# A new order on every engine, new banks and eight slots of exponentials in a fused attention and FP4 feed-forward layer

## The chip, the cores and the metric

The kernel runs on all 8 cores of one Trainium2 chip, each core on one of the 8 batch entries, with no exchange between cores. The time is that of the slowest core, in device microseconds.

## The reference, cut to what matters

```python
# per core: x is [512, 128]; 16 heads of width 8
x = x + attn(layernorm(x))      # causal softmax(q k^T / sqrt(8)) v, then Wo
x = x + ffn(layernorm(x))
# ffn: y = down(silu(gate(x)) * up(x)), widths 128 -> 352 -> 128; each linear is
def fp4_linear(x, w): return fp4_quant_dequant(x) @ fp4_quant_dequant(w).T
# fp4_quant_dequant, per block of 16: scale = max(max|x| / 6, 1e-12);
#   round |x / scale| to 0, 0.5, 1, 1.5, 2, 3, 4, 6; times sign and scale
```

## The kernel before

The 512 rows are 4 tiles of 128 (index i, 0 to 3), in two halves of 256 (index f). Heads are taken in 4 groups g of 4. There is no planner at run time: the table ORDER holds, for each engine, a written list of steps, each with its indices, and each engine works through its list strictly in order, waiting on semaphores ahead of a step. A step that waits holds up everything behind it in the same list. BANK gives the PSUM bank or banks (0 to 7) of each step's output; `claim` makes TensorE wait, before it writes a bank, until the step that used that bank last has been read out. The output DMAs are issued by SyncE (OUT.i), the input DMAs at the start.

The steps, by the names of the lists:
- XT0.f transposes the normalised x, XD0.f copies it out; PQ.f.side projects Q (side 0) and K (side 1) in float32; HI.f.side drains the product rounded to fp32r on ScalarE, LW.f.side takes the exact remainder on VectorE; RP4.f places both parts into four stacks of 32 rows, LO.f.g drains stack g (on ScalarE or VectorE, as listed). V.f projects values, VD.f drains them (four small copies).
- S4.i.g0 computes a set of causally masked scores of tile i, in two halves (ap 0 and 1), each over two banks. M.i.ap.g0 is the maximum over each row of one half (VectorE, from PSUM): 512 columns in tile 0, 1024 in tile 1, 768 in tile 2, 1024 in tile 3. SH.i.gh splits the negated maxima in two parts (two small operations, L348 and L350), T.i.gh transposes them, TD.i.gh drains them.
- E.i.ap.g0, or E4.i.g0 for both halves, computes the scores again, transposed, with the maxima subtracted inside the product; X.i.ap.g0 is the exponential on ScalarE into one of PT_SLOTS slots; PV.i.g multiplies by the values. A slot is free again when the PV steps that read it are done. WIDE is 2 for tiles 0 and 1 (two groups in a set), 1 for tiles 2 and 3.
- OD drains, OT transposes, NO normalises (L670, L672), ONT and OND transpose and drain, OA and OP add x and project into a bank, AD (L678, L680) and CE (L685) are the second layer norm, RS.i (L515, L517) its reciprocal root on GpSimd.
- The x chain of a tile is x_absmax, x_scale, x_inverse, x_nudged, x_quotient, x_binade (a mask), x_rounder (an addition), x_rounded, x_rest, x_quantised; then XT, XTD, gate G, up U, SI on ScalarE, GT and HM on VectorE, the same chain for h, HT, HTD, DA and DN (down), YD. Where `_rounded` is on VectorE, the step `_rounder` is left out, since the addition is done in the same instruction. The weights have a chain w_ of their own, in three parts of 384 columns (0 gate, 1 up, 2 down), then WT and W. Each chain step waits for the one before it by a semaphore of its tile.
- B.n.width is n filler matmuls into a bank that is about to be written over; they compute nothing that is used.

Names in the trace: L782 filler, L712 mask, L732 score, L745 and L753 the two parts of E, L889 PV, L899 OT, L923 XT, L930 gate and up, L660 M, L564 X, L524 any drain on ScalarE.

## Time and profile before

| | us |
|---|---|
| median of 3 runs (lowest, highest) | 89.69 (89.63, 89.85) |
| the profiled execution's own time | 89.77 |
| its span, slowest core (core 0) | 88.0 |
| spans of the other cores | 85.9 to 87.8 |
| TensorE, VectorE, ScalarE, GpSimd busy | 75.9, 63.1, 42.3, 34.6 |

The span runs from the first to the last instruction of the core; the execution's time has 1.77 us more around it. All trace times are of core 0. Busy times of an engine are sums of its instructions; on TensorE a matmul's record includes its way through the array, so that the start of the next record says better how long a step occupies the engine.

### The profile page before, as it was taken

Reading aid. Unit: us, or ns where it says so; the run is one execution under the profiler, and the core shown is the slowest. Engines: PE = TensorE matmul, PEld = TensorE weight load, DVE = VectorE, ACT = ScalarE, POOL = GpSimd, SP = SyncE. Lnnn points to the kernel's source line nnn. Section 1 sums busy time; section 2 is a strip of 40 time slices with the busy share of each in tenths; the row PEclk is TensorE's granted clock in tenths of the full one; section 3 lists DMA queues with packets and bytes.
Section 4 is the critical chain, followed back from the end, with each engine's and each line's share of the span. In section 5 each row is a group of like instructions: output and inputs, shape, how many; then the busy total and the mean of one; then the engine's idle time right before and its main releaser. Section 6 shows DMA issues by size and latency. Waiting matters only on the chain.

```text
span 88.0 us, 2432 instructions; the slowest of 8 cores (85.9 to 88.0 us)
## 1 busy us (share of the span) xinstructions
PE 75.9 (86%) x944; PEld 54.6 (62%) x944; DVE 63.1 (72%) x140; ACT 42.3 (48%) x79; POOL 34.6 (39%) x86
## 2 busy tenths in 40 slices
PE   0697999589999999999989999999999978677660
PEld 0234885456766677777767866756976767446440
DVE  5754577996784997889955669587955986868900
ACT  6701348010645585641587675588959823033021
POOL 6972000030304699994102387205569873000000
PEclk9999999999999999999999999999999999999999
DMA  1584000000000000000000000000000000000000
GB/s 31 150 164 161 0 0 0 0 0 7 4 0 4 7 0 0 0 7 0 0 0 7 0 7 4 0 0 7 0 0 7 0 0 30 30 0 7 30 0 30
DMA packets 1563, 1.53 MB, mean 17 GB/s; under 512 B 144, under 2 KB 1424, under 8 KB 1552
## 3 DMA queue, kind: packets, MB, share of 16 engines
q1 hardware_dynamic: 1552, 1.38, 5.9%
q8 instruction: 8, 0.13, 0.6%
q14 instruction: 3, 0.02, 0.1%
HBM read 1.11 MB, written 0.26 MB: 16 GB/s over the span
## 4 chain that ended last, share of the span: by engine, by line
PE 63%; DVE 15%; POOL 11%; issue 4%; ACT 3%; POOLq 1%; DVEq 0%
PE ps L782 11%; PE ps L712 9%; PE ps L889 7%; PE ps L745 6%; PE ps L732 6%; PE ps L753 5%; PE ps L798 3%; PE ps L930 3%; POOL h_sum L373 2%; DVE h_binade L369 2%; PE ps L851 2%; POOL h_quotient L367 2%; PE ps L822 2%; PE ps L917 2%; DVE h_binade L371 1%
## 5 line engine op out<-in xcount | busy, mean ns | idle before, releaser
L564 ACT ACTIVATE pt<-ps 128x1024 f32<-128x1024 f32 (+2 forms) x24 | 20.8, 882 | 12.8 <-PE ps L753 12.8
L660 DVE TENSOR_REDUCE negmax<-ps 128x2 f32<-128x768 f32 (+3 forms) x24 | 24.0, 1042 | 4.0 <-PE ps L732 3.8
L782 PE MATMUL ps<-identb 128*128 128x256 bf16 (+1 forms) x75 | 13.9, 317 | 3.9 <-POOL maskt L475 3.0
L782 PEld LDWEIGHTS ps<-identb 128*128 128x128 bf16 x75 | 6.9, 103 | 8.6 <-issue 3.0
L889 PE MATMUL ps<-pt,vaug 128*32 128x128 f32 x320 | 11.0, 276 | 0.2
L889 PEld LDWEIGHTS ps<-pt,vaug 128*32 128x32 f32 x320 | 8.1, 109 | 2.2 <-issue 1.7
L348 POOL CAST shift<-negmax 128x8 fp32r<-128x8 f32 x8 | 1.5, 192 | 17.2 <-DVE negmax L660 17.2
L753 PE MATMUL ps<-stk 32*128 32x128 f32 x160 | 7.9, 257 | 0.0
L753 PEld LDWEIGHTS ps<-stk 32*128 32x128 f32 x160 | 7.7, 186 | 0.2
L745 PE MATMUL ps<-shT,sel 4*128 4x128 f32 (+3 forms) x64 | 7.6, 390 | 0.0
L712 PE MATMUL ps<-maskb,identb 128*128 128x128 bf16 (+1 forms) x48 | 5.7, 237 | 0.9 <-DVE negmax L660 0.9
L712 PE MATMUL ps<-maskt,identb 128*128 128x128 bf16 (+1 forms) x48 | 6.3, 238 | 0.0
L732 PE MATMUL ps<-stk 32*128 32x256 f32 (+3 forms) x64 | 5.7, 389 | 0.0
L524 ACT ACTIVATE shT<-ps 128x128 fp32r<-128x128 f32 x8 | 2.2, 277 | 7.2 <-PE ps L851 7.2
L745 PEld LDWEIGHTS ps<-shT,sel 4*128 4x128 f32 x64 | 3.9, 182 | 2.5 <-issue 1.7
L953 PE MATMUL ps<-wdT,hqT 128*128 128x128 f32 x24 | 3.6, 288 | 1.5 <-ACT hqT L524 1.5
L515 POOL TENSOR_SCALAR yveps<-ymv 128x1 f32<-128x1 f32 x4 | 0.8, 192 | 10.4 <-DVE ymv L680 10.4
L712 PEld LDWEIGHTS ps<-maskb,identb 128*128 128x128 bf16 x48 | 3.6, 100 | 1.8 <-DVE negmax L660 1.0
L712 PEld LDWEIGHTS ps<-maskt,identb 128*128 128x128 bf16 x48 | 3.5, 97 | 1.7 <-issue 1.0
L953 PEld LDWEIGHTS ps<-wdT,hqT 128*128 128x128 f32 x24 | 3.0, 191 | 2.2 <-ACT hqT L524 2.2
L798 PE MATMUL ps<-xnT,wa 128*128 128x256 f32 x8 | 3.9, 606 | 0.6 <-ACT xnT L524 0.6
L524 ACT ACTIVATE hqT<-ps 128x384 f32<-128x384 f32 x4 | 2.0, 491 | 4.2 <-PE ps L938 4.1
(130 smaller groups left out, 142.6 us busy)
## 6 DMA issues: line engine op xcount, KB each, us to landing
wraw<-w_ffn SPq DMA_DIRECT2D x1, 576.0 KB, 5.7
xs<-x SPq DMA_DIRECT2D x2, 128.0 KB, 2.8
wa<-w_attn SPq DMA_DIRECT2D x2, 128.0 KB, 3.5
out<-ys SPq DMA_DIRECT2D x4, 64.0 KB, 1.5
```

Source lines behind the costliest of these rows:

```text
L524: return nc.scalar.activation(dst, src, ACT.Copy)
L564: nc.scalar.activation(pt[:, slot(i, g0), 2 * ap:2 * ap + 2, 0:w], ps[:, b0:b1 + 1:b1 - b0, 0:w], ACT.Exp, scale=SCALE).then_inc(e_done, 1)
L660: nc.vector.tensor_reduce(negmax[:, i, 2 * ap:2 * ap + 2, g0:g0 + n], ps[:, b0:b1 + 1:b1 - b0, 0:n * w].rearrange("p b (n w) -> p b n w", ...
L712: nc.tensor.matmul(ps[:, b, 0:n * w].rearrange("p (n w) -> p n w", n=n)[:, :, w - P:w], identb[:, :], mask[:, :].unsqueeze(1).to_broadcast ...
L732: mm = nc.tensor.matmul(ps[:, b, gl * w:(gl + 1) * w], stk[r:r + VW, 0, g0 + gl, i * P:(i + 1) * P], stk[r:r + VW, 1, g0 + gl, 0:w], start ...
L745: nc.tensor.matmul(ps[:, b, gl * w:(gl + 1) * w].rearrange("p (j q) -> p j q", q=P), sel[r:r + 4, (g0 + gl) % 2, :], shT[r:r + 4, i, g0 // ...
L753: mm = nc.tensor.matmul(ps[:, b, o:o + P], stk[r:r + VW, 1, g0 + gl, j * P:(j + 1) * P], stk[r:r + VW, 0, g0 + gl, i * P:(i + 1) * P], sta ...
L782: nc.tensor.matmul(dst, identb[:, :], identb[:, :].unsqueeze(1).to_broadcast([P, width // P, P]), start=first, stop=True, skip_group_check ...
L798: nc.tensor.matmul(ps[:, b, 0:HS], wa[:, side, :], xnT[:, HS * f:HS * (f + 1)], start=True, stop=True).then_inc(projected, 1)
L889: last = nc.tensor.matmul(ps[VW * a:VW * (a + 1), b, g // PAIR * P:(g // PAIR + 1) * P], vaug[:, j, G * g + a, :], pt[:, slot(i, g0), a, o ...
L930: nc.tensor.matmul(ps[:, b, 0:F], xqT[:, i, :], (wgT if name == "G" else wuT)[:, 0:F], start=True, stop=True).then_inc(chain[i], 1)
L953: last = nc.tensor.matmul(ps[:, b, 0:D], hqT[:, i, f * P:(f + 1) * P], wdT[:, f, :], start=False, stop=(f == FT - 1), skip_group_check=True)
```

## The change

The lists of TensorE, ScalarE, VectorE and GpSimd get another order, with 41 instead of 66 fillers of 256 columns; the banks are assigned anew; exponentials get eight slots in place of six. Some steps change engine: LO.0.3 and LO.1.1, LO.1.3 go to ScalarE and LO.1.0 to VectorE; the shift split SH.3.1, w_rest.0, w_quantised.1, x_quotient.0, x_quotient.2, x_quantised.1, x_quantised.2 and h_quantised.1 go from GpSimd to VectorE; w_rounder.2 goes from ScalarE to VectorE; x_quantised.3 and h_quantised.2 go from VectorE to GpSimd. A new step XS (an exponential of one bank) is defined and stands in no list; E banks are released each by its own count. The most of the bank table is left out here.

```diff
--- before.py
+++ after.py
@@ -53,66 +53,66 @@
 
 
 WIDE = (2, 2, 1, 1)
-PT_SLOTS = 6
+PT_SLOTS = 8
 SILU = (2, 3)
 
 KEPT = (3,)
 
 ORDER = {
     "pe":
-        "B.9.512 XT0.0 PQ.0.0 PQ.0.1 XT0.1 V.0 PQ.1.0 V.1 RP4.0 PQ.1.1 B.1.256 S4.1.0 B.3.256 S4.0.2 S4.1.2 B.6.256 "
-        "T.0.1 B.1.256 S4.0.0 B.2.256 E.0.0.2 B.1.256 E.0.1.2 RP4.1 PV.0.3 PV.0.2 T.0.0 S4.2.0 B.5.256 E.0.0.0 E.0.1.0 "
-        "S4.2.2 PV.0.0 PV.0.1 T.1.1 T.1.0 B.2.256 E.1.1.0 S4.2.3 B.5.256 E.1.1.2 S4.3.0 B.2.256 WT.2 E.1.0.0 B.3.256 "
-        "S4.2.1 B.2.256 E.1.0.2 B.1.256 S4.3.1 PV.1.0 PV.1.2 PV.1.3 T.2.0 S4.3.3 WT.0 T.2.1 PV.1.1 T.3.0 E4.2.3 OT.1 "
-        "OA.1 OT.0 B.3.256 ONT.1 E4.2.2 OP.1 ONT.0 PV.2.3 E4.2.0 OA.0 OP.0 WT.1 PV.2.2 E4.2.1 PV.2.0 S4.3.2 XT.1 "
-        "PV.2.1 G.1 E4.3.0 OT.2 OA.2 U.1 ONT.2 T.3.1 XT.0 OP.2 E4.3.3 G.0 U.0 E4.3.1 PV.3.3 PV.3.0 E4.3.2 DA.1 XT.2 "
-        "PV.3.1 G.2 U.2 PV.3.2 HT.1 DA.0 OT.3 OA.3 DN.1 ONT.3 HT.0 OP.3 DN.0 DA.2 B.13.256 XT.3 G.3 U.3 HT.2 DN.2 "
-        "B.16.256 HT.3 DN.3 ",
+        "B.9.512 XT0.0 PQ.0.0 PQ.0.1 XT0.1 V.0 RP4.0 PQ.1.1 S4.0.0 B.2.256 S4.0.2 S4.1.0 T.0.0 PQ.1.0 E.0.1.0 T.0.1 "
+        "E.0.0.0 RP4.1 S4.1.2 B.3.256 E.0.1.2 S4.3.0 E.0.0.2 T.1.0 B.4.256 T.1.1 S4.2.0 E.1.1.2 B.6.256 E.1.1.0 S4.2.2 "
+        "B.4.256 E.1.0.0 B.4.256 E.1.0.2 B.1.256 S4.2.3 PV.0.2 PV.0.3 PV.0.0 PV.1.1 S4.3.1 PV.1.0 PV.1.3 T.2.1 PV.0.1 "
+        "PV.1.2 S4.2.1 E4.2.3 OT.1 B.1.256 OT.0 S4.3.3 T.2.0 ONT.0 V.1 ONT.1 OA.0 OP.0 E4.2.2 T.3.0 OA.1 B.1.256 OP.1 "
+        "B.1.256 E4.2.1 B.5.256 E4.3.1 B.1.256 E4.2.0 PV.2.1 WT.1 PV.2.2 S4.3.2 WT.0 PV.2.0 XT.0 PV.2.3 E4.3.0 XT.1 "
+        "OT.2 G.0 U.0 ONT.2 T.3.1 OA.2 OP.2 G.1 U.1 E4.3.3 E4.3.2 PV.3.1 PV.3.0 PV.3.3 PV.3.2 XT.2 WT.2 OT.3 OA.3 DA.1 "
+        "ONT.3 OP.3 HT.1 G.2 DA.0 DN.1 U.2 B.1.256 HT.0 XT.3 G.3 U.3 DN.0 B.4.256 HT.2 DA.2 DN.2 B.2.256 HT.3 B.1.256 "
+        "DN.3 ",
     "act":
-        "XD0.0 HI.0.0 XD0.1 HI.0.1 HI.1.0 VD.1 VD.0 LO.0.0 HI.1.1 LO.0.2 TD.0.1 X.0.0.2 X.0.1.2 LO.1.0 LO.1.2 TD.0.0 "
-        "X.0.0.0 X.0.1.0 TD.1.0 OD.0 TD.1.1 w_rounder.2 w_rounder.1 X.1.1.0 w_rounder.0 X.1.1.2 W.2 X.1.0.0 X.1.0.2 "
-        "TD.2.0 W.0 TD.2.1 OD.1 TD.3.0 X.2.0.3 X.2.1.3 OND.1 X.2.1.2 OND.0 X.2.0.2 X.2.1.0 W.1 X.2.0.0 X.2.1.1 X.2.0.1 "
-        "XTD.1 OD.2 SI.1 X.3.1.0 OND.2 TD.3.1 XTD.0 X.3.0.0 X.3.0.3 X.3.1.3 SI.0 X.3.1.1 X.3.0.1 X.3.0.2 XTD.2 X.3.1.2 "
-        "SI.2 OD.3 HTD.1 YD.1 OND.3 HTD.0 YD.0 XTD.3 SI.3 HTD.2 YD.2 HTD.3 YD.3 ",
+        "XD0.0 HI.0.0 HI.0.1 VD.0 XD0.1 LO.0.0 LO.0.2 HI.1.1 LO.0.3 TD.0.0 HI.1.0 X.0.1.0 TD.0.1 X.0.0.0 LO.1.1 LO.1.2 "
+        "LO.1.3 X.0.1.2 X.0.0.2 TD.1.1 TD.1.0 X.1.1.2 X.1.1.0 X.1.0.0 w_rounder.0 X.1.0.2 TD.2.1 OD.0 OD.1 X.2.1.3 "
+        "X.2.0.3 OND.0 TD.2.0 OND.1 VD.1 w_rounder.1 X.2.0.2 X.2.1.2 TD.3.0 X.2.0.1 X.2.1.1 X.3.0.1 X.3.1.1 X.2.0.0 "
+        "X.2.1.0 W.0 W.1 XTD.0 OD.2 X.3.1.0 SI.0 XTD.1 OND.2 X.3.0.0 TD.3.1 SI.1 X.3.0.3 X.3.1.3 X.3.1.2 X.3.0.2 OD.3 "
+        "OND.3 XTD.2 W.2 HTD.1 SI.2 YD.1 XTD.3 HTD.0 SI.3 YD.0 HTD.2 YD.2 HTD.3 YD.3 ",
     "dve":
-        "ST.0 ST.1 AG.0 ST.3 ST.2 AG.1 XN.1 XN.0 XN.3 XN.2 w_absmax LW.0.0 LW.0.1 w_scale w_inverse LW.1.0 LO.0.1 "
-        "LO.0.3 LW.1.1 M.1.0.0 M.0.1.2 M.0.0.2 M.1.1.0 M.1.1.2 M.0.0.0 M.0.1.0 M.1.0.2 LO.1.1 LO.1.3 M.2.0.0 M.2.1.0 "
-        "w_nudged M.2.1.2 w_binade.2 w_binade.1 M.2.0.2 w_binade.0 M.2.0.3 M.2.1.3 M.3.1.0 M.3.0.0 M.2.0.1 M.2.1.1 "
-        "M.3.0.1 M.3.1.1 M.3.0.3 M.3.1.3 NO.1 NO.0 AD.1 CE.1 x_absmax.1 x_scale.1 x_inverse.1 x_nudged.1 AD.0 CE.0 "
-        "x_absmax.0 x_binade.1 x_rounder.1 x_scale.0 x_inverse.0 x_nudged.0 x_binade.0 x_rounder.0 M.3.0.2 M.3.1.2 "
-        "NO.2 GT.1 HM.1 AD.2 CE.2 x_absmax.2 x_scale.2 x_inverse.2 x_nudged.2 h_absmax.1 h_scale.1 h_inverse.1 "
-        "x_binade.2 x_rounder.2 GT.0 h_nudged.1 HM.0 h_absmax.0 h_binade.1 h_rounder.1 h_scale.0 h_inverse.0 "
-        "h_nudged.0 h_binade.0 h_rounder.0 HM.2 h_absmax.2 NO.3 h_scale.2 h_inverse.2 h_quotient.2 AD.3 h_binade.2 "
-        "CE.3 x_absmax.3 x_scale.3 x_inverse.3 x_nudged.3 x_quotient.3 x_binade.3 x_rounded.3 x_rest.3 x_quantised.3 "
-        "h_rounded.2 h_rest.2 h_quantised.2 HM.3 h_absmax.3 h_scale.3 h_inverse.3 h_quotient.3 h_binade.3 h_rounded.3 "
-        "h_rest.3 h_quantised.3 ",
+        "ST.0 ST.1 AG.0 ST.3 XN.1 XN.0 ST.2 AG.1 XN.2 XN.3 LW.0.0 LW.0.1 w_absmax LO.0.1 w_scale w_inverse LW.1.1 "
+        "M.0.1.0 M.0.0.0 M.0.0.2 M.0.1.2 M.1.0.0 LW.1.0 M.1.1.0 LO.1.0 w_nudged M.1.1.2 M.1.0.2 M.3.1.0 M.3.0.0 "
+        "M.2.1.0 M.2.0.0 w_binade.2 w_binade.1 M.2.0.2 M.2.1.2 w_binade.0 w_rounder.2 M.2.1.3 M.2.0.3 M.3.1.1 M.3.0.1 "
+        "M.2.1.1 M.2.0.1 NO.0 NO.1 M.3.1.3 AD.0 CE.0 M.3.0.3 x_absmax.0 AD.1 CE.1 x_scale.0 x_absmax.1 x_inverse.0 "
+        "x_scale.1 x_inverse.1 x_nudged.0 x_nudged.1 x_quotient.0 w_quantised.1 x_binade.1 x_binade.0 w_rest.0 "
+        "x_rounder.0 x_rounder.1 M.3.1.2 x_quantised.1 M.3.0.2 SH.3.1 NO.2 GT.0 HM.0 AD.2 CE.2 x_absmax.2 GT.1 HM.1 "
+        "h_absmax.1 x_scale.2 h_scale.1 h_absmax.0 x_inverse.2 x_nudged.2 h_scale.0 h_inverse.1 x_quotient.2 "
+        "h_nudged.1 x_binade.2 h_inverse.0 x_rounder.2 h_nudged.0 h_binade.1 x_quantised.2 h_rounder.1 h_binade.0 "
+        "h_rounder.0 NO.3 h_quantised.1 AD.3 CE.3 x_absmax.3 x_scale.3 x_inverse.3 x_nudged.3 x_quotient.3 x_binade.3 "
+        "x_rounded.3 x_rest.3 HM.2 h_absmax.2 h_scale.2 h_inverse.2 h_quotient.2 h_binade.2 h_rounded.2 HM.3 h_rest.2 "
+        "h_absmax.3 h_scale.3 h_inverse.3 h_quotient.3 h_binade.3 h_rounded.3 h_rest.3 h_quantised.3 ",
     "pool":
-        "HZ ZR PL.0.0 PL.0.1 R0.0 PL.1.0 PL.1.1 R0.1 VO SH.0.1 SH.1.0 SH.0.0 SH.1.1 w_quotient.2 w_quotient.1 "
-        "w_quotient.0 w_rounded.2 w_rest.2 w_quantised.2 w_rounded.1 w_rest.1 w_quantised.1 SH.2.1 w_rounded.0 "
-        "w_rest.0 SH.2.0 w_quantised.0 SH.3.0 RS.1 x_quotient.1 RS.0 x_rounded.1 x_rest.1 x_quotient.0 x_quantised.1 "
-        "x_rounded.0 x_rest.0 x_quantised.0 SH.3.1 RS.2 x_quotient.2 x_rounded.2 x_rest.2 x_quantised.2 h_quotient.1 "
-        "h_rounded.1 h_quotient.0 h_rest.1 h_quantised.1 h_rounded.0 h_rest.0 h_quantised.0 RS.3 ",
+        "ZR R0.0 PL.0.0 R0.1 PL.0.1 PL.1.0 PL.1.1 SH.0.0 SH.0.1 SH.1.0 w_quotient.2 VO w_quotient.0 HZ SH.1.1 "
+        "w_quotient.1 w_rounded.2 w_rest.2 SH.2.1 SH.2.0 w_rounded.0 SH.3.0 RS.0 w_rounded.1 RS.1 w_rest.1 "
+        "x_quotient.1 w_quantised.2 w_quantised.0 x_rounded.0 x_rest.0 x_quantised.0 x_rounded.1 x_rest.1 RS.2 "
+        "h_quotient.1 x_rounded.2 x_rest.2 h_quotient.0 h_rounded.1 h_rest.1 h_rounded.0 RS.3 h_rest.0 h_quantised.0 "
+        "x_quantised.3 h_quantised.2 ",
     "sp": "OUT.1 OUT.0 OUT.2 OUT.3",
 }
 
 
 BANK = {
-    "XT0.0": "7", "PQ.0.0": "0", "PQ.0.1": "1", "XT0.1": "2", "V.0": "7", "PQ.1.0": "6", "V.1": "5",
...
+    "XT0.0": "7", "PQ.0.0": "0", "PQ.0.1": "1", "XT0.1": "7", "V.0": "6", "RP.0.0": "5", "RP.0.1": "4",
...
+    "E.3.0.3": "01", "E.3.1.3": "45", "E.3.0.2": "23", "E.3.1.2": "67", "O.3": "1", "XT.2": "0", "WT.2": "7",
+    "OT.3": "6", "OP.3": "5", "DN.1": "4", "ONT.3": "6", "HT.1": "6", "G.2": "3", "DN.0": "7", "U.2": "6",
+    "HT.0": "0", "XT.3": "6", "G.3": "6", "U.3": "4", "HT.2": "6", "DN.2": "7", "HT.3": "6",
 }
 
@@ -281,7 +281,7 @@
             return max(PVS.index((i, g)) for g in range(g0, g0 + WIDE[i])) + 1
 
 
-        def emptied(name, *at):
+        def emptied(bank, name, *at):
             if name == "XT0":
                 return xnT_ready, number("act", "XD0", *at)
             if name == "PQ":
@@ -295,7 +295,7 @@
             if name == "T":
                 return shift_drained, number("act", "TD", *at)
             if name == "E":
-                return e_done, number("act", "X", *at)
+                return e_done, exponentials(*at, banks("E", *at).index(bank))
             if name == "OT":
                 return chain[at[0]], done("o_normalised", *at)
             if name == "ONT":
@@ -324,7 +324,7 @@
             for bank in banks(name, *at):
                 before = [use for use in BANK_USES[:mine] if bank in banks(use[0], *use[1])]
                 if before:
-                    pe.wait_ge(*emptied(before[-1][0], *before[-1][1]))
+                    pe.wait_ge(*emptied(bank, before[-1][0], *before[-1][1]))
 
         def bits(ap):
             return ap.bitcast(I32)
@@ -348,6 +348,14 @@
             eng.tensor_copy(pairs[:, :, :, 0].bitcast(F32R), source).then_inc(shift_ready[i, gh], 1)
             engine.wait_ge(shift_ready[i, gh], 1)
             eng.tensor_tensor(pairs[:, :, :, 1], source, pairs[:, :, :, 0], ALU.subtract).then_inc(shift_ready[i, gh], 1)
+
+        def exponentials(i, ap, g0, a):
+
+            n = 0
+            for name, at in steps("act"):
+                n += {"X": PAIR, "XS": 1}.get(name, 0)
+                if (name, at) in (("X", (i, ap, g0)), ("XS", (i, ap, g0, a))):
+                    return n
 
         def placings(f, g):
 
@@ -505,7 +513,7 @@
                 elif name == "K":
                     i, ap, g0 = at
                     n, w = WIDE[i], P * (i + 1)
-                    pool.wait_ge(e_done, number("act", "X", i, ap, g0))
+                    pool.wait_ge(e_done, max(exponentials(i, ap, g0, a) for a in range(PAIR)))
                     diag = pt[:, slot(i, g0), 2 * ap:2 * ap + 2, 0:n * w].rearrange("p a (n w) -> p a n w", n=n)[:, :, :, w - P:w]
                     nc.gpsimd.affine_select(out=diag, in_=diag, compare_op=ALU.is_ge, fill=0.0, base=0,
                                             pattern=[[0, 2], [0, n], [1, P]], channel_multiplier=-1).then_inc(mask_done, 1)
@@ -553,6 +561,15 @@
                     b, = banks("T", *at)
                     act.wait_ge(shift_turned, number("pe", "T", *at))
                     drain(shT[:, i, gh, :], ps[:, b, 0:P]).then_inc(shift_drained, 1)
+                elif name == "XS":
+                    i, ap, g0, a = at
+                    w = WIDE[i] * P * (i + 1)
+                    b = banks("E", i, ap, g0)[a]
+                    act.wait_ge(e_full, number("pe", "E", i, ap, g0))
+                    k = SLOTS_IN_TURN.index((i, g0))
+                    if k >= PT_SLOTS:
+                        act.wait_ge(pv_done, last_pv(*SLOTS_IN_TURN[k - PT_SLOTS]))
+                    nc.scalar.activation(pt[:, slot(i, g0), 2 * ap + a, 0:w], ps[:, b, 0:w], ACT.Exp, scale=SCALE).then_inc(e_done, 1)
                 elif name == "X":
                     i, ap, g0 = at
                     w = WIDE[i] * P * (i + 1)
@@ -562,7 +579,7 @@
                     if k >= PT_SLOTS:
                         act.wait_ge(pv_done, last_pv(*SLOTS_IN_TURN[k - PT_SLOTS]))
                     nc.scalar.activation(pt[:, slot(i, g0), 2 * ap:2 * ap + 2, 0:w], ps[:, b0:b1 + 1:b1 - b0, 0:w],
-                                         ACT.Exp, scale=SCALE).then_inc(e_done, 1)
+                                         ACT.Exp, scale=SCALE).then_inc(e_done, 2)
                 elif name == "OD":
                     i, = at
                     b, = banks("O", i)
@@ -879,7 +896,7 @@
                         claim(pe, "O", i)
                         pe.wait_ge(v_ones, PAIR * HALVES)
                     pe.wait_ge(v_ready, PAIR * max(number("act", "VD", f) for f in range(i // HT_TILES + 1)))
-                    pe.wait_ge(e_done, max(number("act", "X", i, ap, g0) for ap in range(2)))
+                    pe.wait_ge(e_done, max(exponentials(i, ap, g0, a) for ap in range(2) for a in range(PAIR)))
                     for j in range(i + 1):
                         if j == i and on_gpsimd("K", i, 0, g0):
                             pe.wait_ge(mask_done, max(number("pool", "K", i, ap, g0) for ap in range(2)))
```

## Rows read from the trace of the kernel before

**Rows 1.** The page, parts 1 and 2 (40 slices, in tenths).

```profile
PE 75.9 (86%) x944; PEld 54.6 (62%) x944; DVE 63.1 (72%) x140; ACT 42.3 (48%) x79; POOL 34.6 (39%) x86
...
PEclk9999999999999999999999999999999999999999
```

**Rows 2.** Table of stretches: time, busy time per engine (instructions), TensorE clock, DMA.

```profile
14.20:45.00 30.80, 29.13 (x385) 20.68 (x385) 25.92 (x33) 13.68 (x28) 13.52 (x26) 1.00 0.01 2
45.00:69.50 24.50, 24.23 (x430) 17.93 (x430) 17.29 (x51) 17.99 (x29) 12.00 (x26) 1.00 0.01 3
69.50:79.30 9.80, 7.54 (x57) 6.14 (x54) 7.44 (x24) 2.84 (x8) 3.30 (x5) 1.00 0.04 13
79.30:86.10 6.80, 4.42 (x34) 3.34 (x32) 3.95 (x9) 1.54 (x4) 0.00 (x0) 1.00 0.04 12
```

**Rows 3.** The chain that ended last: shares by engine.

```profile
PE 63%; DVE 15%; POOL 11%; issue 4%; ACT 3%; POOLq 1%; DVEq 0%
```

**Rows 4.** Groups by form: line, operation, shapes, count | busy us, mean ns.

```profile
L660 DVE TENSOR_REDUCE negmax<-ps 128x2 f32<-128x1024 f32 x8 | 9.4, 1222 | 1.1 <-PE ps L732 1.0
...
L660 DVE TENSOR_REDUCE negmax<-ps 128x2 f32<-128x768 f32 x8 | 7.4, 952 | 1.8 <-PE ps L732 1.8
```

**Rows 5.** TensorE's timeline: start, us, line, shapes, count [idle before].

```profile
3.01 4.02 PE L782 MATMUL ps<-identb 128*128 128x512 bf16 x9 [3.01 <-POOL maskt L475]
8.02 2.05 PE L798 MATMUL ps<-xnT,wa 128*128 128x256 f32 x4 [0.56 <-ACT xnT L524]
...
62.25 1.95 PE L889 MATMUL ps<-pt,vaug 128*32 128x128 f32 x64
...
67.06 0.86 PE L930 MATMUL ps<-wgT,xqT 128*128 128x352 f32 x2
67.76 0.76 PE L930 MATMUL ps<-wuT,xqT 128*128 128x352 f32 x2
68.44 1.08 PE L889 MATMUL ps<-pt,vaug 128*32 128x128 f32 x32
...
74.67 1.58 PE L782 MATMUL ps<-identb 128*128 128x256 bf16 x13
77.12 0.30 PE L923 MATMUL ps<-ident,xq 128*128 128x128 f32 x1 [0.87 <-DVE xq L381]
```

**Rows 6.** The chain in order of time, between a maximum and a matmul.

```profile
17.43 0.14 issue
```

**Rows 7.** VectorE's timeline.

```profile
58.26 0.52 DVE L699 SCALAR_TENSOR_TENSOR hh<-sg,ps 128x352 f32<-128x352 f32 x1
...
65.90 0.61 DVE L434 TENSOR_SCALAR h_inverse<-h_inverse 128x22 f32<-128x22 f32 x1
67.40 1.05 DVE L369 TENSOR_SCALAR h_binade<-h_quotient 128x352 int32<-128x352 int32 x1 [0.90 <-POOL h_quotient L367]
68.49 0.83 DVE L371 TENSOR_SCALAR h_binade<-h_binade 128x352 f32<-128x352 f32 x1
...
70.70 0.26 DVE L670 RECIPROCAL rden<-ps 128x16 f32<-128x16 f32 x1 [0.30 <-PE ps L899]
...
71.73 0.85 DVE L440 SCALAR_TENSOR_TENSOR h_quotient<-hh,h_inverse 128x352 f32<-128x352 f32 x1
...
79.30 0.53 DVE L696 TENSOR_TENSOR hh<-ps,sg 128x352 f32<-128x352 f32 x1 [0.77 <-PE ps L930]
...
83.00 0.52 DVE L381 TENSOR_TENSOR hq<-h_quotient,h_scale 128x352 f32<-128x352 f32 x1
```

**Rows 8.** GpSimd's timeline.

```profile
65.53 0.94 POOL L373 TENSOR_TENSOR h_sum<-h_binade,h_quotient 128x352 f32<-128x352 f32 x1 [0.83 <-DVE h_binade L371]
67.33 0.93 POOL L377 TENSOR_TENSOR h_quotient<-h_binade,h_sum 128x352 f32<-128x352 f32 x1
68.34 0.79 POOL L381 TENSOR_TENSOR hq<-h_quotient,h_scale 128x352 f32<-128x352 f32 x1
...
71.42 0.79 POOL L381 TENSOR_TENSOR hq<-h_quotient,h_scale 128x352 f32<-128x352 f32 x1
```

27 rows, old and new, of the table BANK are left out of this document.

## Prediction

> **What bounds the kernel now.** I read the page first. TensorE is busy for 86% of the span and VectorE for 72%, and the granted clock is near full in all slices [rows 1]. The table of stretches cuts the span in five [rows 2]: from 14.2 to 69.5 us TensorE is busy for 53.4 of 55.3 us, so attention (14.2 us on) and the first feed-forward tiles wait for TensorE's own order; in the last two stretches it is busy for 12.0 of 16.6 us, and 3.5 us of that are the fillers B.13 and B.16. The chain that ended last says the same: 63% TensorE, then a tail of VectorE and GpSimd [rows 3]. Its end is a run of single quantising operations of tile 3 on VectorE, to 83.52 us [rows 7]; behind it lie only three transposes, a copy, six matmuls, a copy and the output transfer, 4.5 us to the span's end at 88.0. So there are three accounts: when TensorE has issued the last probabilities-times-values step (PV.3.2, 69.5 us), when VectorE is through tile 3's x chain, and how much VectorE work is left behind that.
>
> The times below come from a walk: each step of the new order starts when its engine is free and its waits are met, and lasts what its rows say. A reader needs these prices: a maximum of 768 or 1024 columns occupies VectorE 0.91 or 1.17 us (the rows' 0.95 and 1.22 us less an overlap of some 0.05) [rows 4]. On TensorE a PV of tile 3 takes 0.95 us (four groups of 16 matmuls in 1.95 are two of them), gate and up 0.70 and 0.68 us, one 256-column filler some 0.11 us (13 in 1.58, of which the last 0.2 is its way through the array) [rows 5]. From VectorE's maximum to the matmul that it releases is 0.14 us [rows 6].
>
> **Start.** Filler B.9.512 is kept and ends at 7.0 us, so the first transpose stays where it is. The two halves of Q and K of half 0 are drained back to back now, so the exact remainder LW.0.1 ends at 11.0 us; V.1 and PQ.1.0 no longer stand before RP4.0, which starts at 11.35 us. Against that, VD.0 (0.79 us) goes ahead of XD0.1 and PQ.1.1 waits for it until 12.7 us, and w_absmax (1.35 us) stands before LO.0.1. The first score set starts at 13.4 us, inside the stretch that TensorE's projections filled until 14.2 us [rows 2]: 0.8 us won. LayerNorm's second half moves behind XN.1 and XN.0 and is ready at 8 us, needed at 10.07: nothing. V.1 comes in 30 us later, beside tile 2: its 0.62 us is moved, not saved.
>
> **Attention.** Fillers: 66 become 41; 37 against 33 lie ahead of PV.3.2 (0.4 us) and 29 against 8 behind it, where they were in idle time, so are worth nothing unless the clock needs them. PQ.1.0 and V.1 (1.2 us) move in; WT.2, XT.2, G.2, U.2 and DA.1 (0.33 + 0.25 + 1.38 + 0.44 = 2.4 us) move out behind PV.3.2. PV steps are issued later, in blocks after all E sets of tiles 1 and 3. Walked forward with all waits: the last maximum of tile 2 ends at 40.5, NO.0 at 41.0, the last E set of tile 3 at 62.5, PV.3.2 at 66.6 instead of 69.5 us [rows 5]. So TensorE comes out 2.9 us ahead. Eight slots for exponentials: with six, the seventh set would wait for tile 0's PV steps, and those are done by 37.9 us, before it is due: zero. The new XS step is in no order, and the per-bank release of an E set is one instruction there: zero.
>
> **Two waits appear on the way.** GpSimd has SH.2.0 ahead of w_rounded.0; that needs the last maxima of tile 2, so GpSimd stands from 36 to 40.6 us with the weights' rounding behind it. The weights then share GpSimd with x 0 and x 1 (1.08 us per weight step with its gap, 0.5 us per x step [rows 8]); x_quantised.1 on VectorE waits until 54.5 us for GpSimd's x_rest.1, and M.3.0.2 stands behind it, and G.0 behind that. The result: the first gate (G.0) only at 56.2 us, and HM.1 ends at 61.0 where it ended at 58.78 us [rows 7]. VectorE itself gets more of this stretch: w_rounder.2 (0.35), w_rest.0 and w_quantised.1 (0.56 each), x_quotient.0 and x_quantised.1 (0.3 each) and both halves of SH.3.1 (0.45, ahead of NO.2) come to it, 2.5 us; two of the four LO copies (1.3 us) leave it for ScalarE, which has idle time before tile 0's exponentials. This is where most of the lead on TensorE stops helping.
>
> **VectorE's account of the tail.** What stands behind HM.1 in the new order, each at its row (0.55 us for an operation on 352 columns, 0.35 for a mask or addition on them, 0.3 on 128, 0.2 on 22), sums to 17.8 us: 61.0 + 17.8 = 78.8 us for the last quantising, against 83.5 now. Moved steps: x_quotient.2, x_quantised.2 and h_quantised.1 come to VectorE (0.3 + 0.3 + 0.5), x_quantised.3 and h_quantised.2 leave (0.3 + 0.5). The rest of the difference are waits, and here the engines' overlap matters. In the trace an addition or mask on VectorE that starts while GpSimd runs an operation on two tensors ends just behind GpSimd's: h_nudged (0.23 us elsewhere) takes 0.61 us and ends at 66.51 beside GpSimd's end at 66.47; a mask of 0.34 takes 1.05 and the addition behind it 0.83, ending 0.19 us behind GpSimd's at 68.26 and 69.13. A two-tensor product, h_quotient.2, takes 0.85 instead of 0.54 us and ends at 72.58, GpSimd's at 72.21 [rows 7, 8]. GpSimd's own times do not grow. Whenever VectorE waits for a GpSimd result and GpSimd's next step is ready, that next step starts 0.1 us sooner. In the new order that is so four times on the path: x_quantised.2 behind h_quotient.0 (0.7 us), h_rounder.0 behind h_rest.1 (0 to 0.9; I take half, the starts being 0.2 us apart), h_quantised.1 behind h_rounded.0 (0.9), with AD.3 queued behind it, and x_scale.3 and x_nudged.3 behind h_rest.0 and h_quantised.0 (0.8 + 0.2 together 1.0), which stand right behind RS.3 on GpSimd. XT.2 waits for x_quantised.2, and OT.3 stands behind XT.2. SI.2, with ScalarE's change of table ahead of it, moves behind HTD.1 and ends near 73.4 us, hidden by x chain 3, since HM.2 is issued at 75 us; it would cost something only if that chain ended 1.6 us sooner. Banks: XT.3 takes U.2's bank and so waits for HM.2, which ends with x_quantised.3, at nothing; S4.3.3 waits 0.4 us for tile 2's last maximum, which is in the walk.
>
> The sum: PV.3.2 at 66.6; x_quantised.2 and so XT.2 at 67.0, OT.3 67.6, NO.3 at 68.4 (before 70.70); h_quantised.1 to 70.5; AD.3 70.6; x_nudged.3 done at 74.0; x_quantised.3 on GpSimd 75.6, HM.2 beside it; HM.3 at 78.0 (before 79.30), with h_rest.2 (0.55) put behind it, which stood before it until now; last quantising 78.0 + 4.2 + 0.6 = 82.8 us (before 83.52). Gain 0.7 us. The execution shown took 89.77 us, 1.77 more than its span, and the runs' median is 0.08 us lower: 89.77 - 0.7 - 0.08 = 89.0 us, 0.8% less.
>
> The Trainium skill's page "SBUF — State Buffer", section "SBUF: two separate sides", says that VectorE and GpSimd share one port pair as an exclusive lock, taken by VectorE's two-port operations and those with two SBUF inputs. The rows agree for masks and for the one product. By that page all four waits stand and the sum is the one above. By the rows alone the two-tensor kind rests on a single overlap; without it 0.7 and 0.9 us fall away and the sum is 87.4.
>
> **Rivals.** (a) The waits for GpSimd do not bite, because VectorE's operation starts first or small ones pass: for it speaks that the 8-element ones never clearly met GpSimd in this trace; against it h_nudged with 22. Then 0.7 + 0.9 + 1.0 = 2.6 us come back: 89.0 - 2.6 = 86.4 us. (b) The lead is eaten: GpSimd's late weights, or one more wait between 44 and 56 us, cost 0.7 us more than walked. Against the walk speaks that it takes the best start of each step; for it, that every hand-over was charged. Then 89.7 to 90, no change or just slower. (c) Slower: TensorE's clock. The fillers in the tail fall from 29 to 8, and between OT.3 and G.3 (67.6 to 76.5 us) TensorE has some 5 us of work in 9. Now it is busy 7.5 of 9.8 us there [rows 2]. At the start of this kernel, at a granted clock of full, filler of 512 columns took 0.45 us each (the 1.2 GHz level), a half of Q or K 1.0 us for 256 columns, where at 2.4 GHz 352 columns take 0.70 [rows 5]. If the level falls before G.3, then G.3 and U.3 cost 0.6 us each more, HT.3 0.3 and DN.3 0.5: 2.0 us, so 91.0. It decides once it costs more than 0.7 us. The Trainium skill's page "TensorE: Matmul & The Clock Gate", section "What's actually happening", has the slow level as the default that activity lifts, which speaks for (c). Against it: 0.87 us of idle before XT.3 left the next gate at 0.70 us.
>
> **Chances.** Forecast 0.40, (a) 0.27, (b) 0.18, (c) 0.15. What a measurement here can tell from no change is 0.3%, or 0.27 us. Faster: 0.36 + 0.27 = 0.63; same: 0.04 + 0.09 = 0.13; slower: 0.09 + 0.15 = 0.24. The bounds: below 86.4 nothing but a clean walk remains, and 90.7 is short of all of (c): range 86.2 to 90.7. The forecast's own range is 88.3 to 89.6.
>
> **What would show it.** First score set at 13.4 us; NO.0 near 41; PV.3.2's end near 66.6; HM.1's end near 61 (if it is before 59, VectorE's account is wrong and (a)'s time or less results); x_quantised.2, h_quantised.1, x_scale.3 and x_nudged.3 each longer than 0.3, 0.5, 0.23 and 0.23 us and ending with a GpSimd operation; G.3 at 0.70 us. The forecast falls if PV.3.2 ends after 68 us, if G.3 takes 1.3, or if those VectorE operations keep their short times.

## The result: 2.6% faster, and the profile after

The changed kernel took 87.47 us (median of 4 runs, 87.06 to 87.64) against 89.72 us (89.63 to 89.85, 4 runs) on the same chip: ratio 0.974, 95% interval 0.9705 to 0.9777. The gain is 2.25 us where 0.7 us was forecast: the right sign, a time inside the range, and a size that was off by 1.5 us. Slow runs (one half of the chip over 1% slower than the other, or the run over 1.5% above the kernel's fastest) are left out of all ratios below but not of the medians; without them the median of the experiment e9 is 87.35 us and that of e10 87.16 us.

The page is that of core 6, the slowest of the profiled execution (its own time 87.64 us). It answers to [rows 1, 3]: TensorE's share falls from 86% to 82% with 25 matmuls fewer, and in the chain VectorE's share doubles. The last copy to the output ends at 82.22 us there; the other 3.6 us are the output transfer, which took 2.0 us in core 0 of before, so that not all of the gain on the engines reaches the time of this one execution.

```profile
span 85.8 us, 2392 instructions; the slowest of 8 cores (84.1 to 85.8 us)
...
PE 70.6 (82%) x919; PEld 50.4 (59%) x919; DVE 64.0 (75%) x146; ACT 42.5 (50%) x80; POOL 31.5 (37%) x79
...
PE 51%; DVE 31%; POOL 6%; issue 4%; ACT 3%; POOLq 0%; DVEq 0%
```

**Two kinds of cores.** The rows of before are of core 0, where the first projections take 2.05 us [rows 5]. Most cores do the same four matmuls in 1.10 us: TensorE is at its 2.4 GHz level by then, in the others only some 4 us later. Both sorts show a granted clock of 1.00. TensorE's timeline of core 1 of before (the first projections; then the gate of tile 3 and the transpose of its h, for later):

```profile
8.02 1.10 PE L798 MATMUL ps<-xnT,wa 128*128 128x256 f32 x4 [0.56 <-ACT xnT L524]
...
75.94 0.83 PE L930 MATMUL ps<-wgT,xqT 128*128 128x352 f32 x2 [0.41 <-ACT xqT L524]
...
81.78 0.52 PE L938 MATMUL ps<-ident,hq 128*128 128x128 f32 x3 [0.82 <-DVE hq L381]
```

and core 0 of the changed kernel:

```profile
8.02 1.10 PE L815 MATMUL ps<-xnT,wa 128*128 128x256 f32 x4 [0.56 <-ACT xnT L532]
```

In the profile of before cores 0 and 7 are late in this sense, in that of after core 2 alone. A late core ends later and sets the time, so the cores must be compared like with like. The cleanest measure is from the start of the first projection to the start of the last quantising (P to Q below): it agrees within 0.1 us over the early cores of either kernel. Before: 73.1 us on early cores, 74.98 and 74.60 on the late ones. After: 71.3 and 72.4 us. So the change gains 1.9 us on early and 2.2 to 2.5 us on late cores, and being late costs 1.2 us where it cost 1.5 to 1.9. Two runs in which, by the spans, no core was late agree that late cores set the time: the kernel before took 88.38 us in one on another chip (its median there is 89.73), the changed kernel 87.06 us. From here on the changed kernel's rows are of core 2, the late one (span 85.4), beside core 0 of before.

The table of stretches, cut where the new order has its turns (it answers to [rows 2]; same columns):

```profile
14.20:45.00 30.80, 29.77 (x395) 21.33 (x395) 25.76 (x38) 14.96 (x30) 10.07 (x28) 1.00 0.01 3
45.00:65.40 20.40, 20.17 (x399) 15.68 (x398) 15.65 (x49) 14.10 (x23) 9.80 (x18) 1.00 0.01 2
65.40:76.20 10.80, 7.71 (x45) 5.62 (x46) 9.55 (x24) 4.74 (x11) 5.60 (x8) 1.00 0.02 6
76.20:83.50 7.30, 4.61 (x34) 3.39 (x32) 4.54 (x11) 1.81 (x5) 0.79 (x1) 1.00 0.07 20
```

From 45.0 to 65.4 us TensorE is busy for 20.17 of 20.40 us; from there to HM.3 VectorE is busy for 9.55 of 10.8 us. TensorE's timeline (answers to [rows 5]): the first score set at 13.11, the four PV steps of tile 3 as one block to 65.39, and tile 3's gate and up at 0.67 us from start to start, so the level has held.

```profile
8.02 2.05 PE L815 MATMUL ps<-xnT,wa 128*128 128x256 f32 x4 [0.56 <-ACT xnT L532]
...
13.11 0.61 PE L729 MATMUL ps<-maskb,identb 128*128 128x256 bf16 x4 [0.19 <-DVE stk L671]
...
61.49 3.90 PE L906 MATMUL ps<-pt,vaug 128*32 128x128 f32 x128
...
74.60 0.83 PE L947 MATMUL ps<-wgT,xqT 128*128 128x352 f32 x2 [0.41 <-ACT xqT L532]
75.27 0.76 PE L947 MATMUL ps<-wuT,xqT 128*128 128x352 f32 x2
```

VectorE's timeline (answers to [rows 7]). From 60.71 on small operations of tiles 2, 1 and 0 are interleaved, and many of them start 0.05 to 0.09 us before the one ahead has ended. The line at 62.60 is x_rounder.2, held as well: 0.65 us where before took 0.23. Then x_quantised.2, h_rounder.0, h_quantised.1, x_scale.3 and x_nudged.3, each two to three and a half times its length elsewhere:

```profile
60.71 0.22 DVE L434 TENSOR_SCALAR x_scale<-x_absmax,yrstd 128x8 f32<-128x8 f32 x1
60.84 0.17 DVE L440 TENSOR_SCALAR h_scale<-h_absmax 128x22 f32<-128x22 f32 x1
60.92 0.51 DVE L438 TENSOR_REDUCE h_absmax<-hh 128x22 f32<-128x352 f32 x1
...
61.72 0.17 DVE L440 TENSOR_SCALAR h_scale<-h_absmax 128x22 f32<-128x22 f32 x1
61.80 0.28 DVE L446 RECIPROCAL h_inverse<-h_scale 128x22 f32<-128x22 f32 x1
...
62.60 0.65 DVE L379 TENSOR_SCALAR x_binade<-x_binade 128x128 f32<-128x128 f32 x1
...
64.47 0.86 DVE L389 TENSOR_TENSOR xq<-x_quotient,x_scale 128x128 f32<-128x128 f32 x1 [0.89 <-POOL x_quotient L385]
...
65.87 0.95 DVE L379 TENSOR_SCALAR h_binade<-h_binade 128x352 f32<-128x352 f32 x1
66.74 0.24 DVE L687 RECIPROCAL rden<-ps 128x16 f32<-128x16 f32 x1
...
67.66 1.23 DVE L389 TENSOR_TENSOR hq<-h_quotient,h_scale 128x352 f32<-128x352 f32 x1 [0.35 <-POOL h_quotient L385]
...
70.34 0.81 DVE L434 TENSOR_SCALAR x_scale<-x_absmax,yrstd 128x8 f32<-128x8 f32 x1 [0.32 <-POOL yrstd L525]
...
71.43 0.59 DVE L436 TENSOR_SCALAR x_inverse<-x_inverse,yrstd 128x8 f32<-128x8 f32 x1
...
76.20 0.52 DVE L713 TENSOR_TENSOR hh<-ps,sg 128x352 f32<-128x352 f32 x1
...
80.46 0.52 DVE L389 TENSOR_TENSOR hq<-h_quotient,h_scale 128x352 f32<-128x352 f32 x1
```

GpSimd's timeline (answers to [rows 8]). The shift split of tile 2 waits to 40.30, w_rounded.0 stands behind it. At 47.87 GpSimd is the one that is held: x_quotient.1 takes 0.84 us, where it took 0.40 in the kernel before, while VectorE runs the product w_quantised.1 (47.90, 0.55 us), so the forecast's "GpSimd's own times do not grow" doesn't hold in the new order. The operations in the tail end at 65.18, 66.62, 68.51, 71.14 and 71.99, each 0.01 to 0.38 us ahead of the end of one of VectorE's five long ones.

```profile
40.30 0.19 POOL L348 CAST shift<-negmax 128x8 fp32r<-128x8 f32 x1 [4.27 <-DVE negmax L677]
...
40.73 1.00 POOL L381 TENSOR_TENSOR w_sum<-w_binade,w_quotient 128x384 f32<-128x384 f32 x1
...
47.87 0.84 POOL L375 TENSOR_TENSOR x_quotient<-yc,x_inverse 128x128 f32<-128x128 f32 x1 [0.61 <-DVE x_inverse L436]
...
64.39 0.79 POOL L375 TENSOR_TENSOR h_quotient<-hh,h_inverse 128x352 f32<-128x352 f32 x1
65.66 0.96 POOL L381 TENSOR_TENSOR h_sum<-h_binade,h_quotient 128x352 f32<-128x352 f32 x1 [0.48 <-DVE h_binade L379]
...
67.58 0.93 POOL L381 TENSOR_TENSOR h_sum<-h_binade,h_quotient 128x352 f32<-128x352 f32 x1
...
70.21 0.93 POOL L385 TENSOR_TENSOR h_quotient<-h_binade,h_sum 128x352 f32<-128x352 f32 x1
71.21 0.78 POOL L389 TENSOR_TENSOR hq<-h_quotient,h_scale 128x352 f32<-128x352 f32 x1
```

### The profile page after: what moved, and what is told of

It is laid out like the page before. It is cut to its first block, busy times and chain, and to the rows that moved or that the text cites. A ratio compares the mean times of both kernels' runs of the same rounds, so it can differ in the third digit from the quotient of the medians.

```text
span 85.8 us, 2392 instructions; the slowest of 8 cores (84.1 to 85.8 us)
## 1 busy us (share of the span) xinstructions
PE 70.6 (82%) x919; PEld 50.4 (59%) x919; DVE 64.0 (75%) x146; ACT 42.5 (50%) x80; POOL 31.5 (37%) x79
## 3 DMA queue, kind: packets, MB, share of 16 engines
q1 hardware_dynamic: 1552, 1.38, 6.1%
## 4 chain that ended last, share of the span: by engine, by line
PE 51%; DVE 31%; POOL 6%; issue 4%; ACT 3%; POOLq 0%; DVEq 0%
PE ps L799 9%; PE ps L729 9%; PE ps L906 7%; PE ps L749 5%; PE ps L762 5%; DVE negmax L677 5%; PE ps L770 4%; DVE hq L389 2%; DVE h_absmax L438 2%; PE ps L868 2%; DVE w_absmax L410 1%; PE ps L947 1%; PE ps L815 1%; DVE h_quotient L448 1%; DVE h_sum L383 1%
## 5 line engine op out<-in xcount | busy, mean ns | idle before, releaser
L677 DVE TENSOR_REDUCE negmax<-ps 128x2 f32<-128x1024 f32 (+3 forms) x24 | 24.1, 1042 | 5.6 <-PE ps L749 5.4
L581 ACT ACTIVATE pt<-ps 128x1024 f32<-128x1024 f32 (+2 forms) x24 | 20.2, 883 | 11.6 <-PE ps L770 11.6
L799 PE MATMUL ps<-identb 128*128 128x256 bf16 (+1 forms) x50 | 11.2, 338 | 3.4 <-POOL maskt L483 3.0
L906 PE MATMUL ps<-pt,vaug 128*32 128x128 f32 x320 | 10.5, 275 | 0.1
L799 PEld LDWEIGHTS ps<-identb 128*128 128x128 bf16 x50 | 4.7, 106 | 6.6 <-POOL maskt L483 3.0
L749 PE MATMUL ps<-stk 32*128 32x128 f32 (+3 forms) x64 | 5.7, 390 | 0.0
L381 POOL TENSOR_TENSOR w_sum<-w_binade,w_quotient 128x384 f32<-128x384 f32 x3 | 3.0, 1002 | 7.1 <-DVE w_binade L379 7.1
L955 PE MATMUL ps<-ident,hq 128*128 128x128 f32 x12 | 2.1, 282 | 2.3 <-DVE hq L389 1.1
```

The source lines that it names most:

```text
L381: return eng.tensor_tensor(t, c, v, ALU.add)
L581: nc.scalar.activation(pt[:, slot(i, g0), 2 * ap:2 * ap + 2, 0:w], ps[:, b0:b1 + 1:b1 - b0, 0:w], ACT.Exp, scale=SCALE).then_inc(e_done, 2)
L677: nc.vector.tensor_reduce(negmax[:, i, 2 * ap:2 * ap + 2, g0:g0 + n], ps[:, b0:b1 + 1:b1 - b0, 0:n * w].rearrange("p b (n w) -> p b n w", ...
L749: mm = nc.tensor.matmul(ps[:, b, gl * w:(gl + 1) * w], stk[r:r + VW, 0, g0 + gl, i * P:(i + 1) * P], stk[r:r + VW, 1, g0 + gl, 0:w], start ...
L799: nc.tensor.matmul(dst, identb[:, :], identb[:, :].unsqueeze(1).to_broadcast([P, width // P, P]), start=first, stop=True, skip_group_check ...
L906: last = nc.tensor.matmul(ps[VW * a:VW * (a + 1), b, g // PAIR * P:(g // PAIR + 1) * P], vaug[:, j, G * g + a, :], pt[:, slot(i, g0), a, o ...
```

## The experiments

All but two start from the changed kernel. "P to Q" is the measure above, in one profiled execution: early cores, then late ones. The ratio is against the kernel before on the same chip, at 89.73 to 90.00 us.

| kernel | median, us | ratio (95%) | P to Q early | late |
|---|---|---|---|---|
| before | 89.72 | | 73.1 | 74.6, 75.0 |
| the change | 87.47 | 0.974 (0.9705 to 0.978) | 71.3 | 72.4 |
| e1 six slots | 88.23 | 0.980 (0.974 to 0.986) | 71.3 | 72.6 |
| e2 no fillers | 93.83 | 1.044 (1.0415 to 1.046) | | |
| e3 tail apart | 87.85 | 0.977 (0.971 to 0.984) | 71.4 | 72.5 |
| e4 weight early | 88.24 | 0.979 (0.973 to 0.985) | 71.3 | 72.2 to 72.7 |
| e5 tail engines back | 89.52 | 1.002 (0.998 to 1.007) | 72.7 to 72.9 | 73.9, 74.0 |
| e6 middle engines back | 88.37 | 0.986 (0.971 to 1.0004) | 71.5 to 71.7 | 72.6 to 72.9 |
| e7 before, no fillers | 100.56 | 1.127 (1.116 to 1.139) | | |
| e8 V.1 at the start | 88.84 | 0.988 (0.985 to 0.992) | 71.5, one 71.7 | 73.2 |
| e9 e3, SI.3 first | 88.11 | 0.981 (0.971 to 0.991) | 70.8 | 72.2 |
| e10 e9, fillers start early | 87.45 | 0.969 (0.965 to 0.9735) | 70.8 | 71.8, 72.0 |
| e11 before, no tail fillers | 93.18 | none | 74.1 to 74.5 | 76.1, 76.2 |
| e12 no tail fillers | 88.59 | 0.983 (0.979 to 0.988) | 71.3, one 71.6 | 72.4, 72.5 |

The medians of kernels with the same P to Q differ by up to 0.8 us (the change, e1, e4). How many of the eight cores are late changes from run to run, one in the profile of the change and five in that of e4; that this is the whole cause of the scatter isn't shown. So below 0.8 us the profile of single cores decides, not the median.

**e1, six slots.** The diff is `PT_SLOTS = 8` to `PT_SLOTS = 6`.

> The changed kernel with six slots of exponentials in place of eight, all else as it is. The order theory (all of the gain is the new order): the seventh set E4.2.1 would reuse a slot whose PV steps end near 36 to 38 us, before the set is ready at 45 us, so 87.5 us as with eight, within 0.3. The slot theory (two more slots let exponentials run ahead): 88.3 us or more, with new idle time of ScalarE in front of tile 2's and 3's exponentials.

Early cores are the same, the late one 0.2 us later, within the spread of late ones. The two more slots explain none of the gain.

**e2 and e7, fillers.** Every filler behind the first nine is left out, of the changed kernel (41) and of the kernel before (66).

```diff
-... S4.0.0 B.2.256 S4.0.2 ... S4.1.2 B.3.256 E.0.1.2 ...
+... S4.0.0 S4.0.2 ... S4.1.2 E.0.1.2 ...
```

> The changed kernel with all 41 fillers of 256 columns taken out (B.9.512 stays). They compute nothing that is used. If the fillers stand on the path: 33 of them lie before PV.3.2, up to 3.6 us earlier there, and the kernel ends 1 to 2 us sooner (85.5 to 86.5). If they fill time in which TensorE would wait for VectorE's maxima anyway (my reading): 87.0 to 87.7, with TensorE's idle time up by 3 to 4 us. If TensorE's clock needs them: matmuls at the 1.2 GHz level in the tail, G.3 at 1.3 instead of 0.67 us, and 88.5 to 89.5.

> The kernel before with its 66 fillers of 256 columns taken out. Theory one (the gain of the change is in its fewer fillers, 33 for 37 on the path and 8 for 29 behind): this kernel is as fast as before or faster. Theory two (fillers keep TensorE at the 2.4 GHz level, as the changed kernel showed without them, 93.8 us and granted clocks near 0.88): this kernel is slower than before by 3 to 7 us, 93 to 96, with matmuls of the 1.2 GHz level in tiles 1 and 2.

Without them both kernels are slower, by 6.4 us (93.83 less 87.47) and 10.8 us. e2's page, and TensorE's timeline of one E set of tile 1 (core 3):

```profile
PEclk9999999999955555599999957999999999958996
```

```profile
28.41 0.61 PE L731 MATMUL ps<-maskt,identb 128*128 128x256 bf16 x2
...
30.41 0.61 PE L731 MATMUL ps<-maskb,identb 128*128 128x128 bf16 x4
```

The set occupies TensorE for 2.0 us (28.41 to 30.41) where a set of the same shape takes 1.14 us with fillers (25.84 to 26.98 on core 2 of the change): the lower level, granted for six slices running. From 14 to 26 us, before the level falls, TensorE is busy for 10.35 of 12 us there against 11.50 with fillers: the fillers fill gaps, and what they buy is the level. The new order holds the level with 25 fewer; whether it gains by having fewer was not tried.

**e3, e9 and e10, the tail.** In e3 x_quantised.3 stands right behind RS.3 on GpSimd, ahead of h_rest.0, so that nothing on GpSimd is ready beside x chain 3; HT.0 goes behind U.3. In e9 SI.3 goes ahead of HTD.0 as well; in e10 the first nine fillers also wait for their own operand alone.

```diff
-        ... h_rounded.0 RS.3 h_rest.0 h_quantised.0 x_quantised.3 ...        # GpSimd
+        ... h_rounded.0 RS.3 x_quantised.3 h_rest.0 h_quantised.0 ...
-        ... U.2 B.1.256 HT.0 XT.3 G.3 U.3 DN.0 ...                           # TensorE
+        ... U.2 B.1.256 XT.3 G.3 U.3 HT.0 DN.0 ...
-        ... XTD.3 HTD.0 SI.3 YD.0 ...                                        # ScalarE, e9, e10
+        ... XTD.3 SI.3 HTD.0 YD.0 ...
-            pe.wait_ge(consts, 4)                                            # e10
+            pe.wait_ge(consts, 2)      # and wait_ge(consts, 4) behind the first filler step
```

> The changed kernel with x_quantised.3 straight behind RS.3 on GpSimd, ahead of h_rest.0 and h_quantised.0, and HT.0 behind U.3 on TensorE. In the profile after, x_scale.3 (0.81) and x_nudged.3 (0.59) end with GpSimd's h_rest.0 and h_quantised.0. If that overlap is what makes them long: 0.23 us each, x_rest.3 ends 0.9 us sooner, and the kernel gains 0.4 to 0.9 (86.6 to 87.1), less what the two moved operations cost later beside tile 2's h chain. If the length is the operations' own or another's: they stay at 0.8 and 0.6, and the time stays or grows because tile 0 ends later (87.5 to 88).

> The changed kernel with x_quantised.3 straight behind RS.3 on GpSimd, HT.0 behind U.3 on TensorE (as in the kernel with the tail apart, where x_scale.3 fell to 0.23 us but HM.3 then waited 0.46 us for SI.3, held up by HTD.0 on ScalarE) and SI.3 ahead of HTD.0. If that queue was what kept the gain: HM.3 0.4 us sooner, last quantising 0.4 us sooner than in the changed kernel, 87.0 to 87.3. If not, 87.4 to 87.9.

> The changed kernel with the tail apart and SI.3 ahead of HTD.0 (as in the kernel of that name), and TensorE's first nine fillers started at 2.5 instead of 3.0 us (they wait for the identity alone; the masks are waited for behind them). If the nine fillers (4.0 us) hold up the first transpose, whose input is there near 6.2 us: first transpose at 6.5 instead of 6.8 us and all behind it 0.3 to 0.5 us sooner, and the cores on which TensorE's clock level rises only near 12 us become fewer: 86.0 to 86.8. If not: 87.0 to 88.1.

e3, VectorE's timeline of core 0, a late one:

```profile
70.28 0.23 DVE L437 TENSOR_SCALAR x_scale<-x_absmax,yrstd 128x8 f32<-128x8 f32 x1 [0.32 <-POOL yrstd L528]
...
70.78 0.23 DVE L439 TENSOR_SCALAR x_inverse<-x_inverse,yrstd 128x8 f32<-128x8 f32 x1
...
74.02 0.85 DVE L451 SCALAR_TENSOR_TENSOR h_quotient<-hh,h_inverse 128x352 f32<-128x352 f32 x1
...
76.26 0.52 DVE L716 TENSOR_TENSOR hh<-ps,sg 128x352 f32<-128x352 f32 x1 [0.46 <-ACT sg L611]
```

x_scale.3 and x_nudged.3 fall from 0.81 and 0.59 to 0.23 us each: GpSimd's operation beside them was the cause. But HM.3 stands where it stood (76.26): h_quotient.2 now meets GpSimd (0.85 for 0.52), and SI.3, behind HTD.0 on ScalarE, comes 0.46 us late. e9 takes the wait for SI.3 away and comes out 0.4 us ahead of the change on early cores, 0.2 on late ones. e10 starts TensorE 0.5 us sooner:

```profile
2.49 3.60 PE L804 MATMUL ps<-identb 128*128 128x512 bf16 x9 [2.49 <-POOL identb L482]
6.76 0.41 PE L812 MATMUL ps<-ident,xn 128*128 128x128 f32 x2 [0.68 <-DVE xn L665]
```

(core 2, TensorE's timeline). The first transpose waits for its input now and comes 0.06 us sooner. The first projection starts at 7.83 us in the middle of the eight cores where it started at 7.98 in the change, so the early start is worth some 0.15 us; single cores of other runs start at 7.4 without it. Six of eight cores have their last copy 0.6 us ahead of the change's, two still are late. Its ratio, 0.969, isn't told apart from the changed kernel's 0.974: the intervals overlap.

**e4, the weights.** Do they eat the lead of TensorE, as the forecast said?

```diff
-        ... w_rounded.2 w_rest.2 SH.2.1 SH.2.0 w_rounded.0 SH.3.0 ...
+        ... w_rounded.2 w_rest.2 w_rounded.0 SH.2.1 SH.2.0 SH.3.0 ...
```

> The changed kernel with w_rounded.0 ahead of SH.2.1 and SH.2.0 on GpSimd, in its idle time of 33 to 39 us. My prediction held that GpSimd's late weights cost part of TensorE's lead: then SH.3.0 and w_rounded.1 start a little sooner, the x chains of tiles 0 and 1 end up to 0.9 us sooner, G.0 with them, and the time falls by 0.2 to 0.7 (86.8 to 87.3). The rival: GpSimd's chain between 41 and 53 us starts with RS.0 and w_rounder.1, which do not move, so nothing changes (87.3 to 87.6).

GpSimd's timeline of e4: w_rounded.0 comes 6.6 us sooner (40.73 in the change), in a gap.

```profile
34.12 1.00 POOL L384 TENSOR_TENSOR w_sum<-w_binade,w_quotient 128x384 f32<-128x384 f32 x1
```

P to Q stays at 71.3 us, and from RS.0 (43.34 us for 43.30) GpSimd's later steps start where they did. So this wait is there as forecast and costs nothing. Nor does the first gate wait for GpSimd at all in the change: TensorE has next to no idle time between 45.0 and 65.4 us, x_quantised.1 ends at 53.86, and G.0 starts at 55.62 behind E4.3.0, XT.1 and OT.2 of its own list.

**e5 and e6, the engines.** e5 sends x_quotient.2, x_quantised.2 and h_quantised.1 back to GpSimd and x_quantised.3, h_quantised.2 to VectorE; e6 sends back those of the middle.

```diff
-        ... RS.2 h_quotient.1 x_rounded.2 x_rest.2 h_quotient.0 h_rounded.1 h_rest.1 h_rounded.0 ...     # e5
+        ... RS.2 x_quotient.2 h_quotient.1 x_rounded.2 x_rest.2 x_quantised.2 h_quotient.0 h_rounded.1 h_rest.1 h_quantised.1 h_rounded.0 ...
-        ... SH.3.0 RS.0 w_rounded.1 RS.1 w_rest.1 x_quotient.1 ...                                       # e6
+        ... w_rest.0 SH.3.0 RS.0 w_rounded.1 RS.1 x_quotient.0 w_rest.1 w_quantised.1 x_quotient.1 ...
```

(e6 also has x_quantised.1 and SH.3.1 on GpSimd and w_rounder.2 on ScalarE.)

> The changed kernel with the engine moves of the tail undone: x_quotient.2, x_quantised.2 and h_quantised.1 back on GpSimd, x_quantised.3 and h_quantised.2 back on VectorE, the order otherwise kept. Account theory (the tail is VectorE's work plus its waits for GpSimd's running operation): VectorE loses 1.1 us of work and gets 0.8, GpSimd's chain before RS.3 grows by 1.6 us, h_quantised.1 no longer takes 1.23 us on VectorE ahead of AD.3, but x_scale.3 meets the same GpSimd operations later; 87.2 to 88.6. If the moves made the gain: 88.8 or more.

> The changed kernel with the engine moves of the middle undone: w_rounder.2 on ScalarE; w_rest.0, w_quantised.1, x_quotient.0, x_quantised.1 and SH.3.1 on GpSimd. GpSimd's chain from 41 to 53 us gets 3.2 us longer (1.0 + 0.84 + 0.4 + 0.4 + 0.5), and the first gate waits for it: XT.0 and G.0 1 to 2 us later, PV.3.2 0.5 to 1.5 us later, the time 88 to 89.5. If GpSimd's chain is not what G.0 waits for, no change: 87.3 to 87.8.

e5 gives back 1.4 to 1.6 us of P to Q and in time the whole gain. VectorE's and TensorE's timelines of its core 1, and the stretch from 66 to 76 us of its cores 1 and 0:

```profile
63.95 1.05 DVE L380 TENSOR_SCALAR h_binade<-h_quotient 128x352 int32<-128x352 int32 x1 [1.60 <-POOL h_quotient L378]
65.03 0.97 DVE L382 TENSOR_SCALAR h_binade<-h_binade 128x352 f32<-128x352 f32 x1
...
68.00 0.30 DVE L698 BATCH_NORM_STATS2 ystats<-ps 128x6 f32<-128x128 f32 x1 [1.50 <-PE ps L937]
```

```profile
66.64 0.30 PE L926 MATMUL ps<-ident,on 128*128 128x128 f32 x1 [1.10 <-DVE on L692]
...
68.39 1.38 PE L950 MATMUL ps<-wgT,xqT 128*128 128x352 f32 x2
```

```profile
66.00:76.00 10.00, 7.83 (x36) 6.03 (x37) 7.59 (x23) 4.48 (x10) 3.98 (x6) 0.83 0.02 7
66.00:76.00 10.00, 5.88 (x32) 4.14 (x33) 7.76 (x22) 4.36 (x10) 4.55 (x7) 1.00 0.02 7
```

With x_quantised.2 in GpSimd's list h_quotient.0 is 0.5 us later there, counted from the first projection; h_binade.0 waits 1.60 us for it, then it and its rounder each run to a GpSimd operation's end, and NO.3 behind them comes 1.0 us later in the same count. VectorE idles 1.5 us behind NO.3, where the change has h_quantised.1. And behind 1.10 us of idle TensorE is at the lower level on core 1: tile 2's gate takes 1.38 instead of 0.76 us. That is not what costs e5 its time: core 0 keeps the level (granted clock 1.00, gate 0.76 us) behind a gap of 1.49 us and has a P to Q of 72.76 us, core 1 72.89. So the level is worth some 0.1 us of the loss, and the length of one gap doesn't settle whether it falls. e6 costs 0.2 to 0.5 us of P to Q.

**e8, V.1 at its old place.** V.1 stands behind V.0 again, its drain behind VD.0.

```diff
-        "B.9.512 XT0.0 PQ.0.0 PQ.0.1 XT0.1 V.0 RP4.0 ...
+        "B.9.512 XT0.0 PQ.0.0 PQ.0.1 XT0.1 V.0 V.1 RP4.0 ...
-        "XD0.0 HI.0.0 HI.0.1 VD.0 XD0.1 LO.0.0 ...
+        "XD0.0 HI.0.0 HI.0.1 XD0.1 VD.0 VD.1 LO.0.0 ...
```

> The changed kernel with V.1 back at the start, in front of RP4.0 on TensorE, with XD0.1 ahead of VD.0 and VD.1 behind it on ScalarE. My prediction had V.1 as moved, not saved: 0.6 us later at the first score set, 0.45 to 0.6 us regained near 40 us, so 87.3 to 87.8. The rival: the first score set starts a chain of waits through VectorE's maxima that takes the 0.6 us to the end, and the slot near 40 us was wait anyway: 88.0 to 88.4.

VectorE's timeline, the last quantising of core 2 (late):

```profile
81.18 0.52 DVE L392 TENSOR_TENSOR hq<-h_quotient,h_scale 128x352 f32<-128x352 f32 x1
```

Early cores lose 0.2 us, late ones 0.7 (80.46 in the change), and being late costs 1.7 us again. In time it is 1.3 us (ratio 0.988 against 0.974, intervals apart); the 0.6 us beyond what a late core shows stay open, and they are no more than kernels of one P to Q differ by.

**e11 and e12, the tail's fillers.** Left out are those behind PV.3.2 alone: B.13 and B.16 of the kernel before, eight in the changed kernel.

```diff
-... OP.3 DN.0 DA.2 B.13.256 XT.3 G.3 U.3 HT.2 DN.2 B.16.256 HT.3 DN.3        # before, e11
+... OP.3 DN.0 DA.2 XT.3 G.3 U.3 HT.2 DN.2 HT.3 DN.3
```

> The kernel before without the fillers behind PV.3.2 (B.13 and B.16), the 37 others kept. If its tail needs them for TensorE's clock level: G.3 and U.3 or HT.3 and DN.3 at the 1.2 GHz level, 0.5 to 2 us slower, 90.2 to 91.7. If the tail's other matmuls keep the level, no change: 89.5 to 89.9.

> The changed kernel without its 8 fillers behind PV.3.2, the 33 others kept. If the loss without any fillers (6 us) comes from attention alone: no change, 87.3 to 87.8. If eight fillers are what holds the level in the tail: G.3, HT.3 or DN.3 at the 1.2 GHz level and 88 to 89.5.

TensorE's timeline of e11, core 1:

```profile
75.42 0.30 PE L926 MATMUL ps<-ident,xq 128*128 128x128 f32 x1 [2.29 <-DVE xq L384]
76.13 1.51 PE L933 MATMUL ps<-wgT,xqT 128*128 128x352 f32 x2 [0.41 <-ACT xqT L527]
...
83.23 0.87 PE L941 MATMUL ps<-ident,hq 128*128 128x128 f32 x3 [2.34 <-DVE hq L384]
```

Behind 2.3 us of idle the gate takes 1.51 instead of 0.83 us and the transposes 0.87 instead of 0.52; the last quantising comes 1.3 us later in P to Q, and the last copy to the output 2.4 us. (e11's four runs lie between 91.55 and 93.44 us and it has no ratio; the rows are of one profiled core.) In e12 seven cores have the P to Q of the change. On core 3 the level fell behind G.3:

```profile
74.24 1.18 PE L950 MATMUL ps<-wuT,xqT 128*128 128x352 f32 x2
```

That is U.3, 0.76 us in the change, and it costs this core 0.3 us of P to Q and 0.35 us behind it. e12's ratio is 0.8 us above the change's, intervals apart, as far as kernels of one P to Q lie apart anyway: the new order's tail keeps the level without fillers on most cores, and what they are worth there lies between nothing and 0.8 us.

## Why the prediction was right in sign and too small

Forecast against core 2 of the change, each an end of the step unless it says start:

| checkpoint | forecast | measured |
|---|---|---|
| first score set, start | 13.4 | 13.11 |
| tile 2's last maximum | 40.5 | 40.23 |
| G.0, start | 56.2 | 55.62 |
| HM.1 | 61.0 | 60.24 |
| PV.3.2 | 66.6 | 65.39 |
| NO.3, start | 68.4 | 66.74 |
| h_quantised.1 | 70.5 | 68.89 |
| x_nudged.3 | 74.0 | 72.02 |
| HM.3, start | 78.0 | 76.20 |
| last quantising | 82.8 | 80.98 |

**What held.** The turns of the walk are all there: TensorE ahead through attention, GpSimd standing behind SH.2.0 to 40.3 us, x_quantised.2, h_rounder.0, h_quantised.1 and the pair of x_scale.3 and x_nudged.3 each stretched to the end of a GpSimd operation. Elsewhere these five take 0.3, 0.35, 0.55, 0.23 and 0.23 us, here 0.86, 0.95, 1.23, 0.81 and 0.59: 2.8 us more, close to the 3.05 us (0.7, 0.45, 0.9, 1.0) in the sum. Rival (a), that these waits do not bite, is out, though its time came nearer; e3 shows the cause for the pair by removing it. Operations of only 8 elements are held too. The Trainium skill's page "SBUF — State Buffer", section "SBUF: two separate sides", has a VectorE operation with two SBUF inputs and a GpSimd operation lock each other out, whichever starts first. The trace agrees both ways: the product x_quantised.2 takes 0.86 us behind the start of GpSimd's h_quotient.0, and GpSimd's x_quotient.1 0.84 us for 0.40 beside a product of VectorE. The sum "by the rows alone", 87.4 us, meets the measured 87.47 by luck: the two waits that it leaves out are there, 0.56 and 0.68 us long, and what makes up for them is work charged too high elsewhere.

**The step that failed** is the sizing of VectorE's account from HM.1 on, "each at its row". The walk charged each operation in turn with its full row and each hand-over in full. Measured, the eleven operations between h_absmax.1 and x_rounder.2, all but one of them small, take 1.9 us (60.71 to 62.60), where the prediction's own prices add up to 2.75: neighbours belong to different tiles, and one starts inside the one before. From HM.1 to the end of x_quantised.2 the walk has 6.0 us and the trace 5.1. That is 0.9 us of the 1.8 by which the last quantising was forecast too late, and it is so although x_rounder.2 was held for 0.4 us, a wait that the walk didn't have. The rest was there before: 0.3 us at the first score set, 0.3 more by G.0, 0.2 more by HM.1. That part lies on TensorE's path, and which of its charges was too high stays open. From NO.3 on forecast and trace keep their distance (1.6 to 2.0 us). (At the prediction's prices the list behind HM.1 adds up to some 17.0 us, not 17.8; the 82.8 comes from the walk and doesn't rest on that sum.) The walk was right about most of what waits for what in the tail, and too slow where independent small work is interleaved.

**"V.1 is moved, not saved"** failed as well. On early cores it costs 0.2 us where it was, on late ones, at the 1.2 GHz level, 0.7: taking it out of the stretch in which TensorE is slow puts it where it runs at 2.4 GHz. Late cores set the time; in e8 it was 1.3 us, of which 0.7 are accounted for. **"GpSimd's late weights"**, named as what holds back the first gate, were the wrong cause: w_rounded.0 6.6 us sooner changes nothing (e4), and G.0 waits for TensorE's own list. HM.1 does end 1.5 us later than before (60.24 for 58.78), but because the gate of tile 1 is issued later in that list (57.77 for 54.56). **Rival (c)** named a real price for the wrong kernel: the lower level in the tail does cost some 2.4 us once TensorE idles 2.3 us (e11), but the changed kernel's gate and up of tile 3 run at the higher level, and e12 has it so on seven of eight cores even without the fillers. That slots are worth nothing (e1) was right; that before's 29 were worth nothing "unless the clock needs them" fell to its own condition.

**Where the gain comes from.** Undone one at a time, the tail's engines give back 1.4 to 1.6 us, the middle's 0.2 to 0.5, V.1's place 0.2 (early) or 0.7 (late): together 1.8 to 2.3 us on early cores, where the change gains 1.9, and 2.3 to 2.8 on late ones, where it gains 2.2 to 2.5. They need not add up so neatly, since each was undone in an order written for the others; what the new order alone, with the old engines throughout, would bring was not tried.

## What to carry to other kernels

Compare cores that are alike: when a kernel on eight cores is timed by its slowest, find what makes a core the slowest (here when TensorE reaches its higher level), and take work out of that stretch. Move a step between engines by asking which queue the next step of another tile stands in; x_quantised.2 takes 0.4 us on GpSimd, and by e5's rows NO.3 comes 1.0 us later for it (it was not sent back alone). Walk for the order of events, but charge independent small operations by the distance between their starts, not by their length: before's own trace already has h_absmax starting at 60.99 us, inside a small operation that runs from 60.85 for 0.23 us.

## What the runs showed of the hardware

- Cores running the same program reach TensorE's 2.4 GHz level some 4 us apart, at a granted clock of 1.00 in either case; it costs a core 1.2 to 1.9 us, by how much TensorE work stands in that stretch.
- Filler matmuls in TensorE's waits are worth 6.4 us (41 of them) and 10.8 us (66); without them the level falls and stays down for six slices running in e2. In the tail alone they are worth 0 to 0.8 us in the new order. The Trainium skill's page "TensorE: Matmul & The Clock Gate", section "What's actually happening", has activity lift the level; e2, e7 and e11 agree.
- On VectorE a small operation that doesn't need the one ahead starts 0.05 to 0.09 us before that one has ended (60.71 + 0.22 against 60.84, 60.84 + 0.17 against 60.92), one that does need it 0.03 to 0.04 us behind its end (70.28 + 0.23 against 70.55, in e3).
- In one run of one program seven cores kept the higher level behind tile 3's gate and one lost it (e12), and in e5 a core kept it behind a gap of 1.49 us where another lost it behind 1.10 us.
